# Score products in the order of the four 64x64 quadrants, with the mask added by 64x64 products

## The chip, the cores and the metric

One NeuronCore of one Trainium2 chip runs the whole kernel. The metric is device time of one execution in microseconds (us). Before the change it is 843.46 us, the median of 3 runs (843.34 to 844.27).

## What is computed

64 images of 3x96x96 are cut into 36 patches each. A linear map and a class token make 37 tokens of width 256 per image (2368 tokens). Then come one attention block with 16 heads of width 16, a gated feed-forward part of width 704, a gate network, and a mixture of 8 experts of width 1024 with two experts per token. Everything is float32. The part that the change touches is the masked score of attention:

```python
i = jnp.arange(s)[:, None]
j = jnp.arange(s)[None, :]
mask = (j <= i) & (i - j <= WINDOW_PER_SIDE)
scores = jnp.einsum('bqhd,bkhd->bhqk', q, k) * scale
scores = jnp.where(mask[None, None], scores, jnp.finfo(scores.dtype).min)
probs = jax.nn.softmax(scores, axis=-1)
out = jnp.einsum('bhqk,bkhd->bqhd', probs, v).reshape(b, s, -1)
```

With 37 tokens the window of 128 never binds, so the mask is causal alone.

## The kernel before, in words

The images go through in 4 groups of 16 (`GROUPS`, 592 tokens each). The first three groups are one loop on every engine; the fourth is written out behind it ("last"). While a group of the loop does its attention, the patches and the embedding of the next group are done in between; the last group has no next one.

Attention of a group takes 8 pairs of images, and a step `s` of `attention_steps` (line 110) lists the TensorE jobs in order: the score product of pair `s`; in some steps two value products, four patch transposes, or one embedding product (`EMBED_STEPS` = 3, 5, 7: 12 passes at line 611); the two transposes of the probabilities of pair `s-2` ("turn", line 700); and the two output products of pair `s-3` ("out", line 714). All other engines follow the same list, each in its own order:

- VectorE (from line 1223): row maximum of the scores (1229), subtraction (1231), after ScalarE's exponential the row sum (1235) and its reciprocal (1237); then in steps 3, 5, 7 the copy of an embedding (1188, 1189); then the attention output of pair `s-3` (1248), which waits for ScalarE's copy `even` (905).
- ScalarE: exponential (885), a copy of values (867) or patches (855) in early steps, copy of the transposed probabilities (896), `even` (905).
- GpSimd (from line 1032): probabilities times reciprocal (1034), then `spread_keys` for pair `s+2` (1015), which writes the buffer `kx`, two deep, that the score product reads, and in steps 2 to 6 two indirect DMAs that list tokens by expert (1025).

PSUM has 8 banks of 512 columns. Scores take banks 4 and 5 or 6 and 7 in turn, so two pairs can be under way. Every other job takes the next of banks 0 to 3 and must wait until its former content has been read (`vacant_for`).

**A score job** (lines 684 to 694). A pair has two images `j`, and 16 heads lie as 4 sets: `m` picks 8 heads out of 16 and the output partitions 64m to 64m+63; `r` picks half of those and the input partitions 64r to 64r+63. One product multiplies the 64 queries (`qT`) of image `j` with 4 heads x 37 keys of `kx`, that is 148 columns, on the 64x64 quadrant (r, m) of the array. The result of `r` is in bank b+r. Ahead of it a 128x128 product of a bf16 identity with a bf16 mask puts 0 or -1e30 into the bank, and the score products add to it. In the order of before, `r` is the outer loop:

```python
for r in range(2):
    b = ps[:, banks.bank(S, "score", i) + r, 0:8 * SEQ]
    pe.matmul(b, ident_bf[:], mask_bf[:], start=True, stop=False, skip_group_check=True)
    for m in range(DM):
        for j in range(2):
            ...
            mm = pe.matmul(b.rearrange("p (h n) -> p h n", h=4)[PITCH * m:PITCH * (m + 1), :, j * SEQ:(j + 1) * SEQ],
                           qT[64 * r:64 * r + 64, m, a:a + PITCH], kx[64 * r:64 * r + 64, i % 2, m, :, j * SEQ:(j + 1) * SEQ],
                           start=False, stop=True, skip_group_check=True)
```

A float32 product appears in the trace as two passes (two weight loads and two matmuls) and a bf16 product or a transpose as one. So a score job is 2 mask passes and 16 score passes, and a kernel run has 32 score jobs. The output products of a pair are on 32-column tiles: image 0 on input partitions 0 to 36, image 1 on 64 to 100.

`alone(pe)` (line 425) puts a semaphore increment of its own behind the waits, so that the next instruction carries none of them.

Of the kernel before, what the change touches and what calls it, by code (L numbers as in the profile page):

```python
# [29 lines left out]
SEQ = GRID * GRID + 1  # L30
D = 256
DM = D // P
# [15 lines left out]
PITCH = 64  # L48
# [180 lines left out]
def build(nc, x, tok_W, tok_b, cls_token, pos_enc, wq, wk, wv, wo, w1, w2, w3, ln1_g, ln1_b, ln2_g, ln2_b,  # L229
          gate_wi, gate_bi, gate_wo, gate_bo, exp_wi, exp_bi, exp_wo, exp_bo, const, out):  # L230
    banks = Banks()
    ctx = ExitStack()
    with ctx:
# [14 lines left out]
        ident_bf = sb("ident_bf", [P, P], BF16)  # L248
        mask_bf = sb("mask_bf", [P, 8 * SEQ], BF16)
# [102 lines left out]
        ps = ctx.enter_context(nc.psum_tensor("ps", [P, 8, 512], F32))  # L352
# [72 lines left out]
        def alone(eng):  # L425


            eng.sem_inc(waits_passed, 1)
# [131 lines left out]
        def _(pe):  # L560
# [15 lines left out]
            for k in range(PK):  # L576
                vacant_for(pe, "setup", "wt", k)
                for m in range(DM):
                    mm = pe.transpose(bank("setup", "wt", k)[:, m * P:(m + 1) * P], wnat[:, m, k * P:(k + 1) * P], ident)
# [5 lines left out]
            for m in range(DM):  # L585
                mm = pe.transpose(bank("setup", "posT", 0)[:, m * SEQ:(m + 1) * SEQ], h0[0:SEQ, 0, m * P:(m + 1) * P], ident[0:SEQ, 0:SEQ])
# [84 lines left out]
            def back(S, g, front):  # L671

                for kind, i in attention_steps(front):
                    if kind == "v":
                        values(S, g, g, i)
                        continue
                    if kind == "patch":
                        patch(S, g, g + 1, i)
                        continue
                    if kind == "embed":  # L680
                        embed(S, g, i)
                        continue
                    vacant_for(pe, S, kind, i, g=g)
                    if kind == "score":
                        pe.wait_ge(kx_ready, g * PAIRS + i + 1)
                        for r in range(2):
                            b = ps[:, banks.bank(S, "score", i) + r, 0:8 * SEQ]
                            pe.matmul(b, ident_bf[:], mask_bf[:], start=True, stop=False, skip_group_check=True)
                            for m in range(DM):
                                for j in range(2):  # L690
                                    a = (2 * i + j) * SEQ
                                    mm = pe.matmul(b.rearrange("p (h n) -> p h n", h=4)[PITCH * m:PITCH * (m + 1), :, j * SEQ:(j + 1) * SEQ],  # L692
                                                   qT[64 * r:64 * r + 64, m, a:a + PITCH], kx[64 * r:64 * r + 64, i % 2, m, :, j * SEQ:(j + 1) * SEQ],
                                                   start=False, stop=True, skip_group_check=True)
                    elif kind == "turn":
                        p, r = i // 2, i % 2
                        pe.wait_ge(probs_ready, g * PAIRS + p + 1)
                        for j in range(4):
                            src = probs[:, p % 3, (4 * r + j) * 2:(4 * r + j) * 2 + 2, :].rearrange("p a n -> p (a n)")
                            mm = pe.transpose(bank(S, kind, i)[:, j * P:(j + 1) * P], src, ident)  # L700
                    else:

                        pair, j = i // 2, i % 2
                        if i == 0:
                            all_read(pe, S, "v", range(EARLY_VALUES, PAIRS // 2), g)
                        if j == 0:
                            all_read(pe, S, "turn", (2 * pair, 2 * pair + 1), g)
                        alone(pe)
                        b = bank(S, kind, i)[:, 0:2 * 2 * SEQ].rearrange("p (m e c) -> p m e c", m=DM, e=2)
                        for m in range(DM):  # L710
                            for q in range(4):
                                r, s = q // 2, q % 2
                                pT = probsT[64 * j:64 * j + SEQ, pair % 2, r, :].rearrange("p (h n) -> p h n", h=4)
                                mm = pe.matmul(b[32 * q:32 * q + 32, m, :, :],  # L714
                                               V[64 * j:64 * j + SEQ, pair, m * P + 32 * q:m * P + 32 * q + 32],
                                               pT[:, 2 * s:2 * s + 2, PITCH * m:PITCH * m + SEQ], start=True, stop=True,
                                               skip_group_check=True)
                    filled(mm, S, kind, i)
                for kind, t in sum_steps(front):
# [6 lines left out]
                    a, n = TILES[t]  # L726
# [3 lines left out]
                    for k in range(DM):  # L730
                        mm = pe.matmul(bank(S, "wo", t)[0:n, 0:D], attnT[:, k, a:a + n], wo_s[:, k, :], start=(k == 0), stop=(k == DM - 1))  # L731
                    filled(mm, S, "wo", t)

                for i in range(2 * len(GLU)):
                    n, f = i // len(GLU), i % len(GLU)
                    if i == len(GLU):
                        turn_tiles(S, "a2", z, g, g, BATCHES[n])
                    for kind, w in (("glu", w1_s), ("up", w3_s)):
# [3 lines left out]
                        for k in range(DM):  # L742
                            mm = pe.matmul(bank(S, kind, i)[0:GLU[f], 0:HALF], w[:, k, f * P:f * P + GLU[f]], a2T[:, k, n * HALF:(n + 1) * HALF],  # L743
                                           start=(k == 0), stop=(k == DM - 1))
# [10 lines left out]
                for i in range(2 * FT):  # L755
                    n, f = i // FT, i % FT
# [645 lines left out]
```

## Time and profile before

| What | Value |
|---|---|
| median of 3 runs | 843.46 us (843.34 to 844.27) |
| span of the profiled execution, first to last instruction | 841.7 us |
| around the span (median less span) | 1.8 us |
| busy in the span: TensorE (PE) | 714.1 us, 85% |
| VectorE (DVE) / ScalarE (ACT) / GpSimd (POOL) | 362.4 / 252.2 / 239.5 us |
| mean granted TensorE clock | 0.895 of full |
| attention of the groups, us from the span's start | 82 to 130, 248 to 298, 418 to 469, 582 to 632 |

The page gives the span and no separate whole time of the profiled execution. How to read the rows: a timeline row gives start, length, engine, line, operation, output and inputs with shapes, how many instructions are merged, and in brackets the engine's idle time just before and what ended it. PE is the matmul itself and PEld the weight load. The granted clock is a share of 2.4 GHz: 1.00 is 2.4 GHz and 0.50 is 1.2 GHz.

### The profile page before, as it was taken

To read this page: it belongs to the slowest core of one execution; us is meant where nothing else is said; L and a number is where in the kernel's file an instruction comes from. 1 tells how busy PE (TensorE), PEld (TensorE's weight loads), DVE (VectorE), ACT (ScalarE), POOL (GpSimd) and SP (SyncE) were. 2 spreads that over 40 slices of the span, in tenths; PEclk is the share of its full clock that TensorE was granted. 3 is DMA by queue.
4 is the path that set the end of the run, shared out by engine and by line. 5 is a ranking of instruction groups with operands and counts; after the bars stand their busy time and mean duration, and the time that the engine had idled before them with its cause. 6 is when DMAs were issued, how large, how long until landed. Compare 5 with 4: busy or idle time off the path is not lost.

```text
span 841.7 us, 12808 instructions
## 1 busy us (share of the span) xinstructions
PE 714.1 (85%) x4273; PEld 496.5 (59%) x4273; DVE 362.4 (43%) x939; ACT 252.2 (30%) x671; POOL 239.5 (28%) x294
## 2 busy tenths in 40 slices
PE   1759899999978999999789899998997999529993
PEld 1636666667665666676556666676675667414441
DVE  1144645346545644464466444645444433302220
ACT  1323432225134422251343321612341225003320
POOL 5024752021226620112266200214652000161110
PEclk8679979999988999999889999999557999759996
DMA  9602100000021000000200000000003020513810
GB/s 260 211 1 57 30 1 2 0 30 1 0 74 45 2 2 0 30 1 1 60 2 2 1 1 30 1 0 31 2 1 101 2 99 31 200 52 118 280 24 9
DMA packets 24836, 37.75 MB, mean 45 GB/s; under 512 B 3698, under 2 KB 20269, under 8 KB 24767
## 3 DMA queue, kind: packets, MB, share of 16 engines
q1 hardware_dynamic: 20592, 34.36, 13.0%
q0 software_dynamic: 2928, 1.24, 1.0%
q10 hardware_dynamic: 1248, 1.23, 0.4%
q8 instruction: 43, 0.70, 0.4%
q14 instruction: 25, 0.20, 0.1%
HBM read 31.14 MB, written 5.68 MB: 44 GB/s over the span
## 4 chain that ended last, share of the span: by engine, by line
PE 61%; issue 16%; DVE 7%; POOL 6%; ACT 6%; DMA 2%; SPq 1%; POOLq 0%; ACTq 0%; DVEq 0%
PE ps L743 11%; PE ps L771 8%; PE ps L751 7%; PE ps L611 5%; PE ps L763 4%; PE ps L825 4%; PE ps L811 4%; PE ps L692 4%; PE ps L700 3%; POOL arena L1015 2%; PE ps L714 2%; PE ps L731 2%; ACT a1T L840 2%; PE ps L645 2%; DMA small_rows<-in_L_ffn_exp_bi 2%
## 5 line engine op out<-in xcount | busy, mean ns | idle before, releaser
L743 PE MATMUL ps<-a1T,glu_area 128*128 128x296 f32 (+1 forms) x384 | 99.4, 416 | 8.1 <-ACT a1T L840 7.6
L743 PEld LDWEIGHTS ps<-a1T,glu_area 128*128 128x128 f32 (+1 forms) x384 | 67.9, 181 | 38.1 <-ACT a1T L840 9.5
L993 POOL TENSOR_SCALAR var_eps<-mv 128x3 f32<-128x3 f32 (+1 forms) x32 | 7.4, 230 | 284.9 <-DVE mv L1127 284.9
L763 PE MATMUL ps<-a1T,gate_area 128*128 128x296 f32 x256 | 66.0, 416 | 8.9 <-ACT a1T L837 8.9
L771 PE MATMUL ps<-gate_area,hidT 128*128 128x256 f32 (+1 forms) x320 | 69.7, 379 | 0.0
L771 PEld LDWEIGHTS ps<-gate_area,hidT 128*128 128x128 f32 (+1 forms) x320 | 58.2, 182 | 10.9
L1025 POOL DMA_INDIRECT expert_lists<-tok,dest x50 | 49.2, 985 | 53.8 <-DVE tokf L1334 41.7
L763 PEld LDWEIGHTS ps<-a1T,gate_area 128*128 128x128 f32 x256 | 47.7, 190 | 25.0 <-ACT a1T L837 10.4
L1034 POOL TENSOR_TENSOR probs<-probs,share 128x592 f32<-128x592 f32 x32 | 39.1, 1222 | 81.9 <-DVE share L1237 81.8
L611 PE MATMUL ps<-hidT,WT 128*128 128x296 f32 x192 | 60.1, 473 | 1.0 <-ACT hidT L855 1.0
L751 PE MATMUL ps<-glu_area,hidT 128*128 128x256 f32 (+1 forms) x240 | 59.6, 394 | 0.0
L840 ACT ACTIVATE a1T<-ps,small 128x128 f32<-128x128 f32 (+1 forms) x80 | 28.6, 457 | 99.5 <-PE ps L569 99.5
L692 PE MATMUL ps<-arena,qT 64*64 64x148 f32 x512 | 56.3, 344 | 0.0
L611 PEld LDWEIGHTS ps<-hidT,WT 128*128 128x128 f32 x192 | 41.7, 222 | 17.3 <-issue 9.2
L751 PEld LDWEIGHTS ps<-glu_area,hidT 128*128 128x128 f32 (+1 forms) x240 | 40.3, 181 | 19.3 <-issue 13.9
L885 ACT ACTIVATE probs<-shifted 128x592 f32<-128x592 f32 x32 | 22.8, 713 | 86.2 <-DVE shifted L1231 86.2
L1015 POOL TENSOR_TENSOR arena<-kT,con 128x296 f32<-128x296 f32 x64 | 43.1, 695 | 10.3 <-ACT kT L876 10.3
L632 PE MATMUL ps<-wv_s,probsT 128*128 128x256 f32 x128 | 34.0, 418 | 13.8 <-issue 10.4
L1266 DVE SCALAR_TENSOR_TENSOR th<-th,ps 128x296 f32<-128x296 f32 (+1 forms) x48 | 22.1, 460 | 51.1 <-PE ps L743 51.1
L913 ACT ACTIVATE th<-ps 128x296 f32<-128x296 f32 (+1 forms) x48 | 20.0, 416 | 76.7 <-PE ps L743 76.7
L700 PE MATMUL ps<-con,probs 128*128 128x128 f32 x256 | 42.3, 319 | 0.2 <-ACT probsT L896 0.2
L692 PEld LDWEIGHTS ps<-arena,qT 64*64 64x64 f32 x512 | 34.8, 153 | 12.0 <-issue 6.3
(151 smaller groups left out, 1122.9 us busy)
## 6 DMA issues: line engine op xcount, KB each, us to landing
arena<-in_x SPq DMA_DIRECT2D x12, 576.0 KB, 5.7
arena<-in_L_ffn_exp_wi SPq DMA_DIRECT2D x2, 1024.0 KB, 4.8
arena<-in_L_ffn_exp_wo SPq DMA_DIRECT2D x2, 1024.0 KB, 7.5
glu_area<-in_L_ffn_exp_wi SPq DMA_DIRECT2D x2, 1024.0 KB, 4.8
glu_area<-in_L_ffn_exp_wo SPq DMA_DIRECT2D x2, 1024.0 KB, 8.2
hidT<-in_L_ffn_exp_wi SPq DMA_DIRECT2D x2, 1024.0 KB, 4.9
hidT<-in_L_ffn_exp_wo SPq DMA_DIRECT2D x2, 1024.0 KB, 7.5
gate_area<-in_L_ffn_exp_wi SPq DMA_DIRECT2D x2, 1024.0 KB, 7.7
```

The costliest lines, as they stand in the source:

```text
L611: mm = pe.matmul(bank(S, "embed", i)[:, 0:HALF], WT[:, k, m * P:(m + 1) * P], patT[:, k, n * HALF:(n + 1) * HALF], start=(k == 0), stop=(k ...
L632: mm = pe.matmul(bank(S, "v", i)[:, j * D:(j + 1) * D], a1P[:, k, a:a + P], wv_s[:, k, :], start=(k == 0), stop=(k == DM - 1))
L692: mm = pe.matmul(b.rearrange("p (h n) -> p h n", h=4)[PITCH * m:PITCH * (m + 1), :, j * SEQ:(j + 1) * SEQ], qT[64 * r:64 * r + 64, m, a:a ...
L700: mm = pe.transpose(bank(S, kind, i)[:, j * P:(j + 1) * P], src, ident)
L743: mm = pe.matmul(bank(S, kind, i)[0:GLU[f], 0:HALF], w[:, k, f * P:f * P + GLU[f]], a2T[:, k, n * HALF:(n + 1) * HALF], start=(k == 0), st ...
L751: mm = pe.matmul(bank(S, "w2", t)[0:n, 0:D], gT[0:h, f, a:a + n], w2_s[0:h, f, :], start=(f == 0), stop=(f == len(GLU) - 1))
L763: mm = pe.matmul(bank(S, "gate", i)[:, 0:HALF], gwi_s[:, k, f * P:(f + 1) * P], yT[:, k, n * HALF:(n + 1) * HALF], start=(k == 0), stop=(k ...
L771: mm = pe.matmul(bank(S, "logit", t)[0:n, 0:D], hidT[:, f, a:a + n], gwo_s[:, f, :], start=(f == 0), stop=(f == FT - 1))
L840: last = act.activation(dst[:, m, a:a + n], bank(S, job, t)[:, m * P:m * P + n], ACT.Identity, scale=small[:, scale + m:scale + m + 1], bi ...
L1015: last = pool.tensor_tensor(kx[:, i % 2, m, :, :], kT[:, m:m + 1, i * 2 * SEQ:(i + 1) * 2 * SEQ].to_broadcast([P, 4, 2 * SEQ]), con[:, C_H ...
L1025: pool.indirect_dma_start(out=lists, out_offset=bass.IndirectOffsetOnAxis(ap=dest[0:n, k, t:t + 1], axis=0), in_=tok[0:n, t:t + 1], in_off ...
L1034: pool.tensor_tensor(probs[:, s % 3, :, 0:SEQ], probs[:, s % 3, :, 0:SEQ], share[:, s % 2, :].rearrange("p (h a) -> p h a", a=1).to_broadc ...
```

## The change

Per score job, the mask is added by four products on 64x64 quadrants (identity and mask are cut to the partitions of `r`, the output to those of `m`), all four ahead of the scores. Then the eight score products go in the order image `j`, `m`, `r`, so that four successive products are on four different quadrants and the two banks alternate. A separate semaphore increment stands behind the two waits of the job. The arithmetic is the same; the passes per job are 4 + 16 where they were 2 + 16.

```diff
                     if kind == "score":
                         pe.wait_ge(kx_ready, g * PAIRS + i + 1)
+                        alone(pe)
+                        b = [ps[:, banks.bank(S, "score", i) + r, 0:8 * SEQ] for r in range(2)]
                         for r in range(2):
-                            b = ps[:, banks.bank(S, "score", i) + r, 0:8 * SEQ]
-                            pe.matmul(b, ident_bf[:], mask_bf[:], start=True, stop=False, skip_group_check=True)
                             for m in range(DM):
-                                for j in range(2):
-                                    a = (2 * i + j) * SEQ
-                                    mm = pe.matmul(b.rearrange("p (h n) -> p h n", h=4)[PITCH * m:PITCH * (m + 1), :, j * SEQ:(j + 1) * SEQ],
+                                corner = slice(PITCH * m, PITCH * (m + 1))
+                                rowg = slice(64 * r, 64 * r + 64)
+                                pe.matmul(b[r][corner, :], ident_bf[rowg, rowg], mask_bf[rowg, :], start=True, stop=False, skip_group_check=True)
+                        for j in range(2):
+                            a = (2 * i + j) * SEQ
+                            for m in range(DM):
+                                for r in range(2):
+                                    mm = pe.matmul(b[r].rearrange("p (h n) -> p h n", h=4)[PITCH * m:PITCH * (m + 1), :, j * SEQ:(j + 1) * SEQ],
                                                    qT[64 * r:64 * r + 64, m, a:a + PITCH], kx[64 * r:64 * r + 64, i % 2, m, :, j * SEQ:(j + 1) * SEQ],
                                                    start=False, stop=True, skip_group_check=True)
```

## Rows read from the trace of the kernel before

**Rows 1.** The page: the span, and busy time by engine.

```profile
span 841.7 us, 12808 instructions
PE 714.1 (85%) x4273; PEld 496.5 (59%) x4273; DVE 362.4 (43%) x939; ACT 252.2 (30%) x671; POOL 239.5 (28%) x294
```

**Rows 2.** Windows in attention: last group, third group (busy per engine, then clock).

```profile
590.00:632.00 42.00, 40.65 (x428) 28.17 (x428) 19.93 (x40) 15.12 (x31) 24.75 (x28) 0.50 0.01 2
452.00:469.00 17.00, 14.94 (x272) 11.25 (x272) 8.40 (x23) 8.32 (x17) 9.48 (x10) 1.00 0.01 1
```

**Rows 3.** Timeline, one step of the last group on TensorE (1.2 GHz).

```profile
601.98 0.43 PE L688 MATMUL ps<-mask_bf,ident_bf 128*128 128x296 bf16 x1
603.52 0.43 PE L688 MATMUL ps<-mask_bf,ident_bf 128*128 128x296 bf16 x1
...
605.07 1.97 PE L700 MATMUL ps<-con,probs 128*128 128x128 f32 x8
...
606.97 0.85 PE L714 MATMUL ps<-probsT,arena 37*32 37x74 f32 x32
607.75 0.43 PE L688 MATMUL ps<-mask_bf,ident_bf 128*128 128x296 bf16 x1
```

**Rows 4.** Timeline, score job of pair 6, second group (2.4 GHz), and what follows.

```profile
282.46 0.30 PE L688 MATMUL ps<-mask_bf,ident_bf 128*128 128x296 bf16 x1
283.37 0.30 PE L688 MATMUL ps<-mask_bf,ident_bf 128*128 128x296 bf16 x1
284.26 1.09 PE L700 MATMUL ps<-con,probs 128*128 128x128 f32 x8
```

**Rows 5.** Timeline in very narrow windows: the first score passes of one half-job.

```profile
602.33 0.52 PE L692 MATMUL ps<-arena,qT 64*64 64x148 f32 x2
602.63 0.46 PE L692 MATMUL ps<-arena,qT 64*64 64x148 f32 x2
602.88 0.47 PE L692 MATMUL ps<-arena,qT 64*64 64x148 f32 x2
```

**Rows 6.** Timeline, output products at 1.2 GHz: image 0 alone, then both images.

```profile
600.14 0.72 PE L714 MATMUL ps<-probsT,arena 37*32 37x74 f32 x16
612.75 0.85 PE L714 MATMUL ps<-probsT,arena 37*32 37x74 f32 x32
```

**Rows 7.** Timeline, step of the last group on the other engines.

```profile
610.97 0.77 DVE L1229 TENSOR_REDUCE top<-ps 128x16 f32<-128x592 f32 x1 [1.68 <-PE ps L692]
614.48 1.19 POOL L1034 TENSOR_TENSOR probs<-probs,share 128x592 f32<-128x592 f32 x1 [0.86 <-DVE share L1237]
614.57 0.50 DVE L1248 SCALAR_TENSOR_TENSOR attnT<-ps,con,even 128x74 f32<-128x74 f32 x2 [0.18 <-ACT even L905]
618.41 0.97 POOL L1025 DMA_INDIRECT expert_lists<-tok,dest  x1 [0.30 <-issue]
```

**Rows 8.** Timeline, waits of TensorE in attention: second and last group.

```profile
253.20 0.47 PE L600 MATMUL ps<-con,xp 96*128 96x96 f32 x3 [0.25 <-ACT arena L867]
261.67 0.30 PE L688 MATMUL ps<-mask_bf,ident_bf 128*128 128x296 bf16 x1 [1.81 <-POOL arena L1015]
264.58 3.82 PE L611 MATMUL ps<-hidT,WT 128*128 128x296 f32 x7
287.70 3.26 PE L611 MATMUL ps<-hidT,WT 128*128 128x296 f32 x12
292.49 0.72 PE L714 MATMUL ps<-probsT,arena 37*32 37x74 f32 x32 [0.65 <-DVE h0T L1189]
590.29 0.41 PE L688 MATMUL ps<-mask_bf,ident_bf 128*128 128x296 bf16 x1 [2.56 <-POOL arena L1015]
```

**Rows 9.** Timeline, first group: pair 6 to the outputs behind the embedding.

```profile
109.89 0.30 PE L688 MATMUL ps<-mask_bf,ident_bf 128*128 128x296 bf16 x1
117.48 5.51 PE L611 MATMUL ps<-hidT,WT 128*128 128x296 f32 x12
123.86 0.82 PE L714 MATMUL ps<-probsT,arena 37*32 37x74 f32 x32
```

## The prediction, before the change had run

> **What bounds the kernel now.** I read the page first, then the windows of each attention stage, the timeline of one step in each, and last the waits of TensorE there. The page shows TensorE busy for 714.1 of 841.7 us [rows 1], so an edit to its work can count, but only where TensorE is what the next step waits for. A share over the whole span does not say that; the stages do.
>
> In the last group's attention TensorE is busy for 40.65 of 42.00 us at a granted clock of 0.50, that is 1.2 GHz [rows 2]. A step there is one score job, two transposes and two output jobs back to back: from 601.98 to 607.75, 5.77 us, of which the score job holds 601.98 to 605.07, 3.09 us [rows 3]. So TensorE is the bound there. In the groups of the loop the clock is mostly 2.4 GHz (1.00 in the window of the third group, with 14.94 of 17.00 us busy [rows 2]); a score job takes 282.46 to 284.26, 1.80 us [rows 4], and TensorE has short waits: for GpSimd's keys ahead of pair 3 (1.81 us), for VectorE's copy of an embedding ahead of outputs (0.65 us) [rows 8]. There the path goes in turn through TensorE and VectorE, and only some of the eight jobs lie on it.
>
> **Inside a score job.** Half a job (one mask product, eight passes) takes 601.98 to 603.52, 1.54 us at 1.2 GHz, and 0.91 us at 2.4 GHz [rows 3, 4]. The passes run in pairs: two start together at 602.33, two at 602.63, two at 602.88 [rows 5], and a fourth pair follows; the spacing of 0.25 us is 148 columns at 2 cycles each. So the two passes of one product already go side by side, and a new pair waits for the last. The third pair goes to the other output half (`m` = 1) and starts no sooner for it. I read this as: 64 input partitions give room to 128 columns of weights at a time, two passes of 64, on whichever quadrant. But the other 64 partitions stand idle all the while.
>
> **Do the two halves of the partitions work side by side?** The output products answer it: image 0 (partitions 0 to 36) alone has 16 passes in 0.72 us, and both images (0 to 36 and 64 to 100) have 32 passes in 0.85 us [rows 6]. The second 16 cost 0.13 us more, so they ran beside the first, into another bank, as the score jobs would.
>
> **The change, part by part.**
>
> The *order* lets both halves run at once. Each has four pairs to do as before, so eight pairs in the time of four.
>
> The *mask* was two products, each ahead of its half. Now it is four 64-column products, two per half. With room for two of 64 columns per half all four go in the time of one; if one at a time, they need one slot of about 0.25 us more (0.12 at 2.4 GHz), and in the worst order two. I take the first, being nearest to rows 5. That the array no longer changes between 128x128 and 64x64 in the middle of a job (602.33 less 601.98 is 0.35 us, where the columns alone need 0.25) can only help; I leave it out.
>
> So a **job costs what half a job cost: 1.54 us cold, 0.91 us warm; it saves 1.55 and 0.90 us.** Lower bound, if four quadrants run at once: two pair slots fewer, 1.54 less 2 x 0.25 = 1.04 us (about 0.65 warm). Upper bound, if nothing runs side by side: 3.09 plus two mask slots, 3.6 us.
>
> The *added increment* stands on TensorE behind the two waits, with the mask's weight load and all later jobs queued behind it. The output jobs have the same one, and it is not seen: they begin at 606.97, 0.07 us ahead of the modelled end of the transposes (605.07 plus 1.97), and the score job, which has none, also begins 0.07 us ahead of the end of the outputs (606.97 plus 0.85) [rows 3]. It is run while earlier passes stream. Only where a job really waits, six jobs on the path, that cover is gone: 0 to 0.18 us each (a hand-over in rows 7 has 0.18), I take 0.5 us in all.
>
> **What of it lies on the path, first three groups.** Four of eight jobs:
> - Pair 0: its exponential stands ahead of ScalarE's copy of values (line 867), for which the patches wait until 253.20 [rows 8], and these hold the pixels and the rest. 0.90.
> - Pair 3: it waits for keys that come out of pair 1's chain, which hangs on those pixels, not on scores 1 and 2. Those two are hidden. Behind pair 3 comes an embedding on TensorE itself, so its saving counts: 0.90 in the first group; in the second and third the job takes 261.67 to 264.58, 2.91 us, as the clock falls in it, and half is 1.45.
> - Pairs 4 and 6: VectorE's chain runs from them to the next; 0.90 each. Pairs 5 and 7 are hidden: pair 7 ends at 287.70, where the embedding starts, and the outputs at 292.49 still wait 0.65 us for VectorE [rows 8]. So VectorE's chain is late next in these steps.
> - In the first group the clock is down around pair 7, the embedding takes 117.48 to about 123.0 (5.51) and TensorE is the bound [rows 9]; pair 7 counts, 1.55.
>
> Sum: 0.90 x 4 + 1.55 = 5.15; 0.90 x 3 + 1.45 = 4.15, twice, 8.3.
>
> **Last group.** Pair 0 counts 0.90, since the keys of pair 2 hang on it (wait of 2.56 us at 590.29 [rows 8]). Pairs 2 and 3, from 590.29 to 601.98, are TensorE's: 2 x 1.55 = 3.1. Then GpSimd becomes the bound: in steps 2 to 6 it has probabilities, keys and two DMAs, 614.48 to 618.41 plus 0.97, 4.90 us [rows 7], with a hand-over 5.0, where TensorE would need 5.77 less 1.55 = 4.22 and VectorE 614.57 plus 0.50 less 610.97 = 4.10. So three steps (pair 4 to 7) shrink from 5.77 to 5.0, 2.3 us, and not by 1.55 each. Pair 7 leads the tail on TensorE: 1.5. Sum 7.8.
>
> Total 5.15 + 8.3 + 7.8 - 0.5 = 20.75 us. The profiled span of 841.7 would be 820.95; with the 1.8 us around it, against the median of 843.46, **822.7 us**. A measurement of this kernel can tell about 0.2%, 1.7 us, from no change.
>
> **Rivals.**
>
> *Four quadrants at once.* Against it stands the third pair of rows 5, on another quadrant and no sooner; but in that order both quadrants take the same input partitions, and the weights are loaded one after another, so the row does not settle it. A job would be 0.5 us shorter cold and 0.25 warm: 3 x 4 x 0.25 + 2 x 0.25 (cold shares) + about 2 in the last group, where GpSimd hides most, 5.5 more: 817. The Trainium skill, "TensorEngine Tiling (Array Packing)", Key Properties, states that tiles operate independently and can load weights and multiply in parallel, with four tiles in the 64x64 mode; by it this rival is the forecast. No row here shows four at once for 64-column passes. Chance 0.18.
>
> *The clock (the rival that ends slower).* Shorter score jobs leave TensorE with less work between embeddings. In the second and third groups it stays at 2.4 GHz from pair 4 on; in the first, with the same mix, it fell, and the stretch from pair 6 to the outputs behind the embedding took 109.89 to 123.86, 13.97 us [rows 9], against 282.46 to 292.49, 10.03 us [rows 4, 8]. A fall costs 3.9 us now, 3.3 with pair 7 halved. If the clock falls behind pair 3 in every group and stays down to the end of attention, that is five falls more, 16.5 us, plus three rounds of transposes and outputs in the tail, about 2 us a group, 6: 22.5 against a gain of 20.75, about 845. It decides from some six such falls on. For it speaks that the last group, with no embedding, is cold throughout [rows 2]; against it, that embeddings are dense and unchanged, and that the last group fell only behind a wait of 2.56 us. The Trainium skill, "TensorE: Matmul & The Clock Gate", HAM oscillation, states that gaps between bursts send the clock back to half rate and that each burst then starts cold; by it this change, which makes gaps longer, loses part of its gain. Chance of the whole 0.07; one or two more falls are likelier, and lie in my range (826 to 830).
>
> *No side-by-side work.* If alternating banks or in-order issue serialise the halves, the job stays near 3.1 to 3.6 us and the time is 843 to 848. Rows 6 speak against it. Chance 0.06. That the change does something else than it says: 0.01.
>
> **How the numbers follow.** Forecast 0.68, four quadrants 0.18, clock 0.07, serial 0.06, other 0.01. The likeliest gives 822.7. Its own range, with the second mask slot (17 jobs x about 0.15 = 2.5), up to two falls (6.6) and a part of the hidden jobs coming out (3), is 820 to 832. Down it takes in the four quadrants with some margin, 815; up a third fall, 836. Faster by over 0.2%: the first two, and a little of the third, 0.87; within 0.2%: part of the serial and clock cases, 0.05; slower 0.08.
>
> **What would show it.** Right: a score job of about 1.5 us at 1.2 GHz and 0.9 at 2.4 in the timeline, passes starting in fours (two per half) 0.25 us apart; in the last group steps of about 5.0 us with TensorE waiting for GpSimd; in the loop's groups the outputs still waiting for VectorE behind embeddings. Wrong: passes starting in eights (four quadrants); pairs still alone (serial); windows between embeddings at 0.50 where they were at 1.00 (clock); or the last group's steps still bound by TensorE.

## The result, and the profile after

The changed kernel takes 814.95 us (median of 4 runs, 812.69 to 816.47), the kernel before in the same comparison 843.74 us (4 runs, 843.34 to 844.27). The ratio is 0.9658 with an interval of 0.9639 to 0.9678: **28.8 us faster**, where 20.75 were forecast. The sign and most of the places were right, the size was not: the stated range was 815 to 836 us, and the time lies just below its lower end.

The page of the kernel after, against [rows 1]: TensorE lost 43 us of busy time, the span 27.0.

```profile
span 814.7 us, 12960 instructions
...
PE 670.9 (82%) x4337; PEld 474.2 (58%) x4337; DVE 362.9 (45%) x939; ACT 251.8 (31%) x671; POOL 239.7 (29%) x294
```

The profiled execution took 816.47 us, the slowest of the four; its trace is read below all the same, and a difference of a few us between versions of the new job is not taken for an effect.

**One score job.** Timeline of TensorE, a job at 1.2 GHz in the last group (590.84) and one at 2.4 GHz in the second (264.59). L692 is the mask, L697 the scores, L705 the transposes, L719 the outputs.

```profile
590.84 0.46 PE L692 MATMUL ps<-mask_bf,ident_bf 64*64 64x296 bf16 x4 [1.43 <-issue]
591.06 1.23 PE L697 MATMUL ps<-arena,qT 64*64 64x148 f32 x16
592.22 1.97 PE L705 MATMUL ps<-con,probs 128*128 128x128 f32 x8
594.12 0.85 PE L719 MATMUL ps<-probsT,arena 37*32 37x74 f32 x32
595.78 0.46 PE L692 MATMUL ps<-mask_bf,ident_bf 64*64 64x296 bf16 x4 [0.82 <-issue]
...
264.59 0.32 PE L692 MATMUL ps<-mask_bf,ident_bf 64*64 64x296 bf16 x4
264.71 0.71 PE L697 MATMUL ps<-arena,qT 64*64 64x148 f32 x16
265.36 1.09 PE L705 MATMUL ps<-con,probs 128*128 128x128 f32 x8
```

From the first mask to the transposes it is 1.38 us cold and 0.77 us warm, where it was 3.09 and 1.80 [rows 3, 4]. The four masks start as one group. The scores start in fours, as these narrow windows (30 ns at 591.15 and at 591.40) show: four passes under way in the first, eight in the second.

```profile
591.06 0.49 PE L697 MATMUL ps<-arena,qT 64*64 64x148 f32 x4
...
591.06 0.74 PE L697 MATMUL ps<-arena,qT 64*64 64x148 f32 x8
```

The sixteen passes start in four groups, at 591.06, 591.30, 591.55 and 591.80 (two of the windows are shown). Before they started in twos, 0.25 us apart [rows 5]. So both halves of the partitions now run at once, and starts in fours are the sign that the prediction gave for its likeliest case.

Starts in fours do not say *which* passes run together. The prediction took them for the two passes of one product, side by side on one quadrant. A later stage of the kernel before speaks against that. Its products L825 are float32 with 64-column weights too, on all 128 input partitions, and they all add to one result on the same 64 output partitions (the two passes of a score product also add to one result). At a granted clock of 1.00, sixteen of their passes took 3.67 us:

```profile
763.94 3.67 PE L825 MATMUL ps<-arena,qk 128*64 128x256 f32 x16
...
763.90:767.60 3.70, 3.70 (x18) 2.17 (x18) 0.00 (x0) 0.17 (x1) 0.00 (x0) 1.00 0.00 0
```

A pass has 256 columns, which at 2 cycles a column (as in [rows 5]) are 0.213 us; sixteen one after another are 3.4 us, in twos 1.7. So these passes went one at a time, although by that reading two of 64 columns would have had room. One pass at a time on each quadrant, with all four quadrants at work, gives starts in fours as well and fits this row too. No kernel here keeps a score job to a single quadrant, so for the scores themselves this stays open. A job takes four start slots by either reading.

**The stages.** Windows of attention in the four groups, from the first mask to the first output projection. After the length come the busy times of PE, PEld, DVE, ACT and POOL, the granted clock, and the DMA share and rate. Before:

```profile
78.98:130.11 51.13, 46.41 (x535) 33.45 (x533) 28.50 (x58) 23.48 (x68) 27.74 (x30) 0.90 0.10 25
248.42:298.51 50.09, 44.72 (x534) 32.30 (x532) 28.41 (x58) 22.79 (x64) 27.69 (x30) 0.93 0.10 25
418.67:469.23 50.56, 44.97 (x535) 32.24 (x532) 28.74 (x58) 22.77 (x64) 27.70 (x30) 0.93 0.01 1
582.26:632.76 50.50, 46.12 (x473) 31.76 (x472) 24.55 (x48) 17.58 (x34) 27.08 (x30) 0.57 0.01 2
```

After:

```profile
79.24:125.94 46.70, 36.83 (x550) 28.39 (x549) 29.93 (x58) 23.38 (x67) 27.77 (x30) 0.93 0.11 27
245.93:289.33 43.40, 36.48 (x550) 28.46 (x549) 28.13 (x58) 23.15 (x66) 27.76 (x30) 0.92 0.12 29
409.55:453.16 43.61, 36.65 (x549) 28.63 (x548) 28.12 (x58) 22.93 (x65) 27.76 (x30) 0.92 0.01 2
566.27:607.13 40.86, 29.08 (x490) 22.41 (x489) 24.16 (x48) 17.39 (x34) 27.15 (x30) 0.75 0.01 2
```

| Stage | gain, us | forecast |
|---|---|---|
| first group's attention | 4.4 | 5.15 |
| from there to the second group's | -1.7 (projection at 1.2 GHz) | 0 |
| second group's attention | 6.7 | 4.15 |
| third group's attention | 6.95 | 4.15 |
| last group's attention | 9.65 | 7.8 |
| all the rest | 1.0 | 0 |
| sum | 27.0 | 21.25, less 0.5 for the increments |

**Where a loop group gained more.** The same stretch, pair 3 to pair 4 of the second group, on TensorE. L611 is an embedding. Before (the job that opens it at 261.67 stands in [rows 8]):

```profile
264.58 5.34 PE L611 MATMUL ps<-hidT,WT 128*128 128x296 f32 x12
269.76 1.04 PE L700 MATMUL ps<-con,probs 128*128 128x128 f32 x8
271.03 0.72 PE L714 MATMUL ps<-probsT,arena 37*32 37x74 f32 x32 [0.23 <-ACT probsT L896]
271.69 0.30 PE L688 MATMUL ps<-mask_bf,ident_bf 128*128 128x296 bf16 x1
```

After:

```profile
258.39 0.46 PE L692 MATMUL ps<-mask_bf,ident_bf 64*64 64x296 bf16 x4 [0.45 <-POOL arena L1020]
258.60 0.88 PE L697 MATMUL ps<-arena,qT 64*64 64x148 f32 x16
259.41 3.26 PE L611 MATMUL ps<-hidT,WT 128*128 128x296 f32 x12
```

The stretch ended at 264.59 with the next mask, after 6.20 us, where it took 10.02. The job brings 1.89 of that and the *unchanged* embedding 2.08, since it runs at 2.4 GHz. These windows tell why (the clock stands third from the right): the clock is down just once in either group. Before:

```profile
262.10:268.70 6.60, 6.60 (x26) 4.29 (x25) 2.80 (x5) 0.81 (x2) 5.04 (x6) 0.50 0.02 3
268.90:299.50 30.60, 27.79 (x417) 20.75 (x417) 15.37 (x38) 13.06 (x26) 16.89 (x19) 1.00 0.01 2
```

After:

```profile
252.30:258.90 6.60, 5.96 (x52) 4.94 (x56) 4.50 (x8) 4.03 (x16) 3.72 (x5) 0.50 0.34 89
259.10:289.60 30.50, 25.85 (x441) 19.91 (x434) 18.02 (x44) 14.08 (x28) 22.21 (x24) 1.00 0.02 2
```

Before it fell in pair 3's job, behind the wait for keys, and slowed an embedding that nothing hides. After it falls ahead of that, in the patches and pair 2's job, which end in a wait for keys in any case (0.45 us of it is left, of 1.81), and is up again when the embedding starts. The other three parts of the group gained about what was forecast: with pairs 0, 3, 4, 6 and the projection starting at 248.42, 261.67, 271.69, 282.46 and 298.51 before, and at 245.93, 258.39, 264.59, 274.30 and 289.33 after, they gained 0.79, 1.06 and 1.02 us, against 0.90 each.

**The last group** is no longer cold throughout (0.75, was 0.57), and TensorE waits in it. GpSimd in the step that holds the job of 590.84 (L1039 probabilities, L1020 keys, L1030 token lists):

```profile
588.26 1.21 POOL L1039 TENSOR_TENSOR probs<-probs,share 128x592 f32<-128x592 f32 x1
589.42 1.32 POOL L1020 TENSOR_TENSOR arena<-kT,con 128x296 f32<-128x296 f32 x2
590.90 1.00 POOL L1030 DMA_INDIRECT expert_lists<-tok,dest  x1 [0.17 <-issue]
592.21 0.97 POOL L1030 DMA_INDIRECT expert_lists<-tok,dest  x1 [0.31 <-issue]
593.20 1.21 POOL L1039 TENSOR_TENSOR probs<-probs,share 128x592 f32<-128x592 f32 x1
```

From 588.26 to 593.20 it is without a pause, 4.94 us, and TensorE's step is as long (590.84 to 595.78) with idle time ahead of the next mask. The forecast said 5.0 us and GpSimd as the bound.

### The profile page after: what moved, and what is told of

Its sections match the earlier page's. It is cut to its first block, busy times and chain, and to the rows that moved or that the text cites. A ratio compares the mean times of both kernels' runs of the same rounds, so it can differ in the third digit from the quotient of the medians.

```text
span 814.7 us, 12960 instructions
## 1 busy us (share of the span) xinstructions
PE 670.9 (82%) x4337; PEld 474.2 (58%) x4337; DVE 362.9 (45%) x939; ACT 251.8 (31%) x671; POOL 239.7 (29%) x294
## 4 chain that ended last, share of the span: by engine, by line
PE 57%; issue 17%; POOL 9%; DVE 7%; ACT 7%; DMA 2%; SPq 1%; POOLq 0%; ACTq 0%; DVEq 0%
PE ps L748 12%; PE ps L776 8%; PE ps L756 7%; PE ps L611 5%; PE ps L768 4%; PE ps L830 4%; PE ps L816 4%; POOL arena L1020 3%; ACT a1T L845 2%; PE ps L736 2%; PE ps L645 2%; PE ps L719 2%; DMA small_rows<-in_L_ffn_exp_bi 2%; POOL qk L1011 1%; PE ps L705 1%
## 5 line engine op out<-in xcount | busy, mean ns | idle before, releaser
L1030 POOL DMA_INDIRECT expert_lists<-tok,dest x50 | 49.3, 986 | 53.6 <-DVE tokf L1339 41.5
L1039 POOL TENSOR_TENSOR probs<-probs,share 128x592 f32<-128x592 f32 x32 | 39.4, 1231 | 58.2 <-DVE share L1242 57.8
L611 PE MATMUL ps<-hidT,WT 128*128 128x296 f32 x192 | 54.6, 440 | 2.3 <-ACT probsT L901 1.1
L611 PEld LDWEIGHTS ps<-hidT,WT 128*128 128x128 f32 x192 | 38.0, 203 | 16.3 <-issue 4.4
L1020 POOL TENSOR_TENSOR arena<-kT,con 128x296 f32<-128x296 f32 x64 | 43.1, 696 | 10.3 <-ACT kT L881 10.3
L1271 DVE SCALAR_TENSOR_TENSOR th<-th,ps 128x296 f32<-128x296 f32 (+1 forms) x48 | 22.1, 460 | 51.1 <-PE ps L748 51.1
L705 PE MATMUL ps<-con,probs 128*128 128x128 f32 x256 | 41.6, 315 | 1.1 <-ACT hidT L860 0.7
L928 ACT ACTIVATE qk<-ps,gate_exp_bias 128x296 f32<-128x296 f32 x64 | 32.9, 514 | 21.7 <-PE ps L768 11.2
L705 PEld LDWEIGHTS ps<-con,probs 128*128 128x128 f32 x256 | 33.9, 161 | 8.1 <-issue 4.3
```

The source lines that it names most:

```text
L611: mm = pe.matmul(bank(S, "embed", i)[:, 0:HALF], WT[:, k, m * P:(m + 1) * P], patT[:, k, n * HALF:(n + 1) * HALF], start=(k == 0), stop=(k ...
L928: act.activation(ex[:, i % 3, :], bank(S, "gate", i)[:, 0:HALF], ACT.Exp, bias=gate_exp_bias[:, f:f + 1])
L1020: last = pool.tensor_tensor(kx[:, i % 2, m, :, :], kT[:, m:m + 1, i * 2 * SEQ:(i + 1) * 2 * SEQ].to_broadcast([P, 4, 2 * SEQ]), con[:, C_H ...
L1030: pool.indirect_dma_start(out=lists, out_offset=bass.IndirectOffsetOnAxis(ap=dest[0:n, k, t:t + 1], axis=0), in_=tok[0:n, t:t + 1], in_off ...
L1039: pool.tensor_tensor(probs[:, s % 3, :, 0:SEQ], probs[:, s % 3, :, 0:SEQ], share[:, s % 2, :].rearrange("p (h a) -> p h a", a=1).to_broadc ...
```

## The experiments

Twelve kernels ran, each beside the kernel before on the same chip (its median was 843.83 to 844.35 us there). Diffs are against the kernel after unless said otherwise, and are shortened to the lines that matter.

**What makes the halves run side by side: the order of the scores or the shape of the mask?**

*order_only*: the new order, but the mask by two 128x128 products, both ahead of the scores.

```diff
                         for r in range(2):
-                            for m in range(DM):
-                                corner = slice(PITCH * m, PITCH * (m + 1))
-                                rowg = slice(64 * r, 64 * r + 64)
-                                pe.matmul(b[r][corner, :], ident_bf[rowg, rowg], mask_bf[rowg, :], start=True, stop=False, skip_group_check=True)
+                            pe.matmul(b[r], ident_bf[:], mask_bf[:], start=True, stop=False, skip_group_check=True)
```

> New order of the score products, but the mask as two 128x128 products ahead of them. If the order is what counts (the two halves of the input partitions work side by side), a job needs one more mask slot and one change of shape than the changed kernel: about 1.75 us at 1.2 GHz and 0.95 at 2.4 instead of 1.38 and 0.76; most of the 28.8 us stays, 818 to 824. If the saved change between 128x128 and 64x64 were the cause, little stays: 838 or more.

Measured: 821.95 us, ratio 0.9744 (0.9706 to 0.9782), a job 1.03 us warm and 1.78 cold. As expected: most of the gain without the small masks, 22.4 us. From mask to scores it now took 590.17 to 590.75, 0.58 us, where the small masks take 0.22.

*mask_only*: small masks, but in the old places and the old order, one half after the other. As an edit of the kernel before (the increment behind the waits is there too):

```diff
 for r in range(2):
     b = ps[:, banks.bank(S, "score", i) + r, 0:8 * SEQ]
-    pe.matmul(b, ident_bf[:], mask_bf[:], start=True, stop=False, skip_group_check=True)
+    rowg = slice(64 * r, 64 * r + 64)
+    for m in range(DM):
+        pe.matmul(b[PITCH * m:PITCH * (m + 1), :], ident_bf[rowg, rowg], mask_bf[rowg, :], start=True, stop=False, skip_group_check=True)
     for m in range(DM):
         for j in range(2):
```

> Masks as 64x64 products, but each pair of them in its old place ahead of its half, and the scores in the old order. If the order counts: a job keeps its eight pairs in a row and saves only the changes of shape, some 0.1 us per half: 838 to 842. If the change of shape counts: near 820.

Measured: 818.4 us, ratio 0.9689 (0.965 to 0.9727), a job 0.98 us warm and 1.69 cold. **A miss, and the one that taught most.** The scores were in the old order, and yet the halves ran together. TensorE's timeline:

```profile
589.31 0.46 PE L691 MATMUL ps<-mask_bf,ident_bf 64*64 64x296 bf16 x2 [1.24 <-issue]
589.53 0.51 PE L695 MATMUL ps<-arena,qT 64*64 64x148 f32 x2
589.57 0.45 PE L691 MATMUL ps<-mask_bf,ident_bf 64*64 64x296 bf16 x2
589.78 1.29 PE L695 MATMUL ps<-arena,qT 64*64 64x148 f32 x14
```

The masks of the second half (589.57) stand in the program behind all eight score passes of the first, but start when two of them have. So TensorE starts a product for an idle part of the array while earlier ones still wait for theirs. If the order is not what kept the halves apart before, the 128x128 mask between them must be. Two kernels tested that.

*barrier*: mask_only, and one 128x128 product of two columns between the halves; the mask overwrites what it writes. As an edit of mask_only:

```diff
     rowg = slice(64 * r, 64 * r + 64)
+    if r == 1:
+        pe.matmul(b[:, 0:2], ident_bf[:], mask_bf[:, 0:2], start=True, stop=True, skip_group_check=True)
     for m in range(DM):
```

> The kernel with 64x64 masks in their old places and the old order (818.4 us), plus one 128x128 bf16 product of 2 columns between the halves of a job, whose result the second half's masks overwrite. It adds 32 products of 2 columns. If a 128x128 product keeps the halves apart, the job is again about as long as before (1.7 us at 2.4 GHz, 3.0 at 1.2) and the time 838 to 844. If it is only the time of the large mask products that counted, the time stays at 818 to 822.

Measured: 842.92 us, ratio 0.9997 (0.9973 to 1.0021), a job 1.73 us warm and 2.97 cold. As expected: two columns take away the whole gain, 24.5 us against mask_only. The increment behind the waits is in this kernel too, and it is no slower than the kernel before (843.83 us beside it), so the increment costs nothing that shows.

```profile
606.53 0.46 PE L693 MATMUL ps<-mask_bf,ident_bf 64*64 64x296 bf16 x2
606.77 1.25 PE L697 MATMUL ps<-arena,qT 64*64 64x148 f32 x8
607.96 0.19 PE L691 MATMUL ps<-mask_bf,ident_bf 128*128 128x2 bf16 x1
608.07 0.46 PE L693 MATMUL ps<-mask_bf,ident_bf 64*64 64x296 bf16 x2
608.32 1.25 PE L697 MATMUL ps<-arena,qT 64*64 64x148 f32 x8
```

The small product starts only behind the first half's eight passes, about when they end, and the second half only behind it. It writes the second half's bank, which the first half does not use, so a shared bank is not what it waits for. Whether the change of shape empties the array, or a product on all partitions just has to wait for both halves, these runs don't separate. The Trainium skill, "TensorEngine Tiling (Array Packing)", Key Properties, states that changing the tiling mode drains TensorE; by that rule the old mask in the middle would have been seen beforehand as the barrier. This run agrees with it (818.4 to 842.92), without telling it from the other reading.

*halves_in_turn*: all small masks ahead, scores in the order r, m, j, that is the old one.

```diff
-for j in range(2):
+for r in range(2):
     for m in range(DM):
-        for r in range(2):
+        for j in range(2):
```

> All four 64x64 masks ahead as in the changed kernel, then all products of the first half of the partitions and then all of the second. If TensorE starts a pass only in program order, the halves go one after the other: a job of about 2.4 us at 1.2 GHz, and 828 to 834. If it looks ahead in its queue past passes that wait for their half (as rows 6 let one suspect), the second half starts about one slot late: about 1.6 us, 815 to 820.

Measured: 814.37 us, ratio 0.9661 (0.9616 to 0.9705), a job 0.84 us warm and 1.44 cold: the second case, and somewhat better than expected. Its first passes also start in fours (from 590.63, the next four by 590.99). The order of the scores is worth 0.06 to 0.07 us a job and nothing that the time shows.

*two_quadrants*: order m, j, r, so that four successive products stay on the two quadrants of one m.

```diff
-for j in range(2):
-    for m in range(DM):
+for m in range(DM):
+    for j in range(2):
         for r in range(2):
```

> As the changed kernel, but the order is output half m, image j, partition half r: successive products alternate between the halves of the partitions and stay on one output half for two images. If a half of the partitions has room for two 64-column passes wherever they lie, nothing changes: 1.38 and 0.76 us a job, 813 to 817. If four different quadrants in turn are needed (weights of one load while another runs), the job grows towards 1.8 us and the time to 820 or more.

Measured: 814.11 us, ratio 0.9649 (0.9609 to 0.9689), a job 0.82 us warm and 1.44 cold. As expected: visiting all four quadrants in turn is not what pays.

**Which jobs lie on the path?** Three kernels have the new job in some places and the old one, behind an `else`, in all others. The condition is this in pairs_1257; in pairs_0346 the numbers are (0, 3, 4, 6), and in last_only it is `S == "last"`:

```diff
+if S == "loop" and i in (1, 2, 5, 7):
     alone(pe)
     b = [ps[:, banks.bank(S, "score", i) + r, 0:8 * SEQ] for r in range(2)]
     ...
+else:
+    for r in range(2):
+        b = ps[:, banks.bank(S, "score", i) + r, 0:8 * SEQ]
+        ...
```

> The new score job only for pairs 1, 2, 5 and 7 of the three groups of the loop, the old one elsewhere. If the prediction's reading of the path holds, these jobs are hidden, apart from pair 7 where the clock is down: gain 0 to 3 us, 841 to 844. If every job counts: half of the loop's gain, 832 or less.

Measured: 844.74 us, ratio 1.0013 (0.9988 to 1.0037). Twelve jobs are shorter, and no gain can be told from zero, at the low end of what was expected. In the second group the trace shows where the time went: behind the embedding at 287.43 the outputs wait for VectorE's copy, now 1.11 us (0.65 in [rows 8]).

```profile
286.24 0.68 PE L698 MATMUL ps<-arena,qT 64*64 64x148 f32 x16
287.43 3.26 PE L611 MATMUL ps<-hidT,WT 128*128 128x296 f32 x12 [0.51 <-ACT probsT L912]
290.53 1.04 PE L716 MATMUL ps<-con,probs 128*128 128x128 f32 x8
292.67 0.72 PE L730 MATMUL ps<-probsT,arena 37*32 37x74 f32 x32 [1.11 <-DVE h0T L1205]
```

> The new score job only for pairs 0, 3, 4 and 6 of the loop's groups, the old one elsewhere. If these lie on the path, the job saves 1.03 us each at 2.4 GHz (measured in the changed kernel), 12 in all, and what the clock gives or takes: 827 to 833. If every job counts alike: about 835.

Measured: 825.44 us, ratio 0.9797 (0.975 to 0.9844), 18.4 us. The places are right, the amount is not: 12 jobs of 1.03 us are 12.4, and the time is below the expected 827 to 833. In this trace the embedding behind pair 3 of the second group takes 4.15 us (5.34 before), and attention takes 45.8, 45.6 and 45.6 us in the three loop groups (51.13, 50.09 and 50.56 before). That is 14.8 us of 18.1 by the trace. Most of the rest lies behind the second and third groups, where twelve passes of the output projection run at full clock, 2.86 us each time (4.50 and 4.54 before).

> The new score job only in the last group. Forecast of the prediction for this part 7.8 us; the trace of the changed kernel has 9.6 for its attention: 833 to 836, with steps of 4.9 to 5.0 us set by GpSimd while it lists tokens.

Measured: 832.75 us, ratio 0.9887 (0.9839 to 0.9936), 11.1 us, a little more than expected; its last group takes 40.73 us, like that of the kernel after. With pairs_0346 (18.4) and pairs_1257 (none) the parts add up to about the 28.8 us of the whole change.

**Is the rest the clock?** Kernels with idle products that keep TensorE occupied in its waits.

*fill_before* (an edit of the kernel before):

```diff
+for _ in range({("loop", 3): 10, ("last", 2): 14}.get((S, i), 0)):
+    pe.matmul(ps[:, banks.bank(S, "score", i), 0:8 * SEQ], ident_bf[:], mask_bf[:], start=True, stop=True, skip_group_check=True)
 pe.wait_ge(kx_ready, g * PAIRS + i + 1)
```

> The kernel before, with idle products (128x128, bf16, written where the mask overwrites them) ahead of two waits for keys: 10 ahead of pair 3 in each loop group, 14 ahead of pair 2 in the last. They fill the waits of 1.81 and 2.56 us behind which the clock stood at 1.2 GHz. Theory (about a third of the change's gain is the clock: the embedding behind pair 3 took about 5.2 us and takes 3.26 after, and the last group was at 1.2 GHz throughout): with the wait filled, that embedding runs at 2.4 GHz in two groups, and the last group's steps fall from 5.77 us to GpSimd's 5.0, so 843 goes to 832 to 839. Rival (the clock falls a little later all the same, or the fillers only delay): 842 to 848.

Measured: 832.73 us, ratio 0.9871 (0.9852 to 0.9889). With more work on TensorE the *old* kernel is 11.5 us faster. Windows of attention in its second, third and last group, the clock third from the right:

```profile
249.60:296.50 46.90, 42.78 (x545) 31.34 (x543) 28.26 (x58) 22.82 (x64) 27.66 (x30) 1.00 0.11 27
416.70:463.60 46.90, 42.84 (x544) 31.32 (x542) 28.26 (x58) 22.78 (x64) 27.70 (x30) 1.00 0.01 2
576.70:623.80 47.10, 42.77 (x487) 29.61 (x485) 24.55 (x48) 17.58 (x34) 27.07 (x30) 0.69 0.01 2
```

In the second and third groups the clock does not fall any more, and they take 46.9 us instead of 50.1 and 50.6: the fall behind the wait for keys costs 3.2 to 3.7 us a group. The last group took 47.1 us for 50.5. The first group keeps its own fall, which comes later, and takes 51.1 us as before; its third embedding is still cold:

```profile
118.06 5.81 PE L611 MATMUL ps<-hidT,WT 128*128 128x296 f32 x12
```

*fill_after* (the product is the same one):

```diff
+for _ in range({("loop", 3): 8, ("last", 2): 20, ("last", 4): 8, ("last", 5): 8, ("last", 6): 6}.get((S, i), 0)):
+    pe.matmul(ps[:, banks.bank(S, "score", i), 0:8 * SEQ], ident_bf[:], mask_bf[:], start=True, stop=True, skip_group_check=True)
 pe.wait_ge(kx_ready, g * PAIRS + i + 1)
```

> The kernel after, with idle products ahead of pair 3 in each loop group (8) and of pairs 2, 4, 5 and 6 in the last (20, 8, 8, 6). Theory (GpSimd sets the steps of the last group, 4.94 us each whatever TensorE's clock; behind pair 3 the embedding is at 2.4 GHz already): 811 to 816, no difference that can be told from the kernel after. Rival (the clock still holds the last group back): 806 to 810.

Measured: 812.0 us (811.26 to 812.38), ratio 0.9629 (0.9611 to 0.9647). Windows of its second and last group:

```profile
241.02:284.40 43.38, 35.00 (x558) 27.00 (x557) 27.98 (x58) 23.28 (x66) 27.71 (x30) 1.00 0.12 29
560.87:601.90 41.03, 30.59 (x531) 22.90 (x531) 24.16 (x48) 17.45 (x34) 27.16 (x30) 0.88 0.01 2
```

Both are as in the kernel after (43.40 and 40.86) though the clock is higher (1.00 and 0.88 for 0.92 and 0.75): what is left of cold time there costs nothing that shows. Its interval and that of the kernel after overlap. In its profile the first group is 3.5 us shorter (43.2), with less cold time, which is also the group in which the profiles of the other versions with the new job differ most (43.2 in two_quadrants, 46.2 in halves_in_turn).

**Is GpSimd the bound of the last group?**

*lists_early*: the token lists leave the steps; four tiles go ahead of them in the loop groups and two in the last, the others behind pair 7 (the waits that stand ahead of the first list move with it and are left out here).

```diff
+early = NT - 1 if front else 2
+for t in range(early):
+    list_tile(t)
 for s in range(PAIRS):
     ...
-    if 2 <= s < 2 + NT:
-        list_tile(s - 2)
+for t in range(early, NT):
+    list_tile(t)
```

> The kernel after, with GpSimd's token lists of steps 2 to 6 issued outside the steps: 4 tiles ahead of them in the loop groups, 2 in the last, the rest behind pair 7. Theory (in the last group GpSimd with two lists a step of about 1 us each is the bound at 4.94 us a step): those steps fall to about 4.2 us at 1.2 GHz (TensorE) and less at 2.4, 3 to 5 us in all, so 809 to 812. Rival one (TensorE or VectorE sets those steps already): 814 to 816. Rival two (the lists ahead of the steps delay the first keys, or those behind them the gathers of the tail, by as much): 814 to 820.

Measured: 813.18 us (812.11 to 815.98), ratio 0.9644 (0.9615 to 0.9674). Windows of the three steps from pair 4 to pair 7, of the kernel after and of this one:

```profile
581.39:595.78 14.39, 10.01 (x186) 7.72 (x181) 9.18 (x19) 6.09 (x13) 12.98 (x15) 0.68 0.02 3
```

```profile
581.52:592.56 11.04, 7.55 (x186) 5.66 (x181) 7.99 (x17) 4.74 (x10) 7.43 (x9) 1.00 0.01 1
```

GpSimd was busy for 12.98 of 14.39 us; without the lists the steps take 11.04, so it was the bound there. The clock rose as well (0.68 to 1.00), but clock alone does not shorten these steps: fill_after has more of it and the same last group. The last two steps take 4.29 and 4.01 us, with TensorE waiting, near the 4.10 us that the prediction had for VectorE's chain. But little of the 3.35 us reaches the end, and the time misses the expected 809 to 812. The tail takes 12.51 us instead of 11.35: TensorE waits 1.91 us in it for ScalarE's copy, up to 597.35. The lists behind pair 7 do not hold it there, since they start only at 599.33, and GpSimd itself waits for VectorE until 597.98. The output projection starts 2.06 us earlier by the trace (605.07 for 607.13) and runs partly at 1.2 GHz (sixteen passes in 6.66 us, 5.38 in the kernel after), and the stage two further on starts at 644.6 in both. Next to the spread of the two kernels the time is the same.

*lists_early_fill*: lists_early with the loop of fill_after, cut to two places.

```diff
+for _ in range({("loop", 3): 8, ("last", 2): 20}.get((S, i), 0)):
```

> As the one with the lists outside the steps, and with idle products ahead of pair 3 in each loop group (8) and of pair 2 in the last (20). Theory: with GpSimd no longer the bound of the last group's steps, TensorE is, and its clock counts there: 1 to 3 us less than without the fillers, 807 to 811. Rival (VectorE's chain of about 4.1 us a step is next, or the clock is up in any case): the same as without the fillers.

Measured: 815.97 us (815.49 to 820.71), ratio 0.969 (0.9654 to 0.9726). A miss. Its last group is the shortest of all (37.04 us against 40.86), but the second group takes 45.65 us, where lists_early without the idle products has 43.47. Of that, 1.1 us lie ahead of pair 3, whose job comes behind eight idle products at 1.2 GHz (1.89 us), and the rest at the end of attention, where the clock falls again; behind it, twelve passes of the output projection take 5.38 us (2.86 in pairs_0346). Where a fall lands is not steered by filling one wait.

No version beat the kernel after by more than these measurements tell apart.

## Why the prediction was right and wrong

**Right: what the job becomes, and the path.** Both halves run at once (starts in fours), GpSimd is the next bound of the last group at 5.0 us a step (4.94), pairs 1, 2, 5 and 7 are hidden (pairs_1257: no change), and VectorE is late next behind embeddings. The 1.55 us for pair 7 of the first group are not seen, though: pairs_1257 has that job too. At full clock on both sides the second group takes 46.9 us (fill_before) and 43.3 to 43.4 us (fill_after): the new job itself is worth 3.5 to 3.6 us a group. That this equals four jobs of 0.90, as the sum had it, is in part luck: a job saves 1.03, so some of it is lost in other waits. The added increments show nowhere; the 0.5 us for them was too much.

**The step that failed: the clock stood in the sum as a possible loss alone.** "A fall costs 3.9 us now" was used for falls that might be added. That the falls already there, behind the wait of 1.81 us in two loop groups and of 2.56 us in the last [rows 8], could move or go was not costed, though the prediction's own rows had an embedding cold there. The sum left the cold embedding behind pair 3 as it was. It came to run at full clock, which gave 2.08 us in the second group and is most of the 2.5 to 2.8 us beyond the forecast in each of the two groups. fill_before shows the same from the other side: without the fall the old kernel's groups are 3.2 to 3.7 us shorter. The rival in which shorter jobs make for more cold time went the other way: the mean granted clock rose from 0.895 to 0.908. In the first group the profiled execution did lose: the gain was 4.4 us for 5.15, and 1.7 were given back right behind it.

The Trainium skill, "TensorE: Matmul & The Clock Gate", HAM oscillation, has gaps between bursts send the clock back to half rate. The traces agree in that the falls of the later groups stand behind waits, and that filling those took them away or shortened them (fill_before, 11.5 us). The first group's fall before fits less well: the longest wait shortly ahead of it is 0.66 us (at 109.17). And this change made several waits longer, and the time cold on the path got less, since what counts is which work a fall lands on.

**Mis-sized: the job.** It saves 1.03 us warm and 1.71 cold, not 0.90 and 1.55. The prediction had named the reason and left it out as something that "can only help": from the small masks to the first scores it takes 0.22 us cold and 0.12 warm, where from the 128x128 mask it took 0.35 cold [rows 3, 5] and 0.23 warm (271.69 to 271.92). In the last group, with fewer steps at 1.2 GHz as well, the gain was 9.65 us for 7.8. Pairs 0, 3, 4, 7 and the projection start at 582.26, 595.13, 601.98, 619.30 and 632.76 before and at 566.27, 576.54, 581.39, 595.78 and 607.13 after: 2.60 for 2.45 up to pair 3, 2.00 for 1.55 in the next step, 2.93 for 2.3 in the three steps that GpSimd sets, 2.11 for 1.5 in the tail.

The lower end of the range, 815, had been set for passes that start in eights. They do not, so that the measured time comes so near to it is luck.

**Wrong without harm to the sum: the cause.** "The *order* lets both halves run at once" does not hold. The order alone is worth nothing measurable once the small masks stand ahead (halves_in_turn 814.37, two_quadrants 814.11); the small mask alone brings 26 us of 28.8 (mask_only). What kept the halves apart was a 128x128 product between them. Moving it ahead of both halves (order_only, 821.95) or making it 64x64 (mask_only, 818.4) takes it out of the way. The large masks ahead with the scores in the old order were not run. That the forecast of the job came near is luck to this extent: the change did both things at once.

The reading of [rows 5] under it, that the two passes of one product go side by side on one quadrant, is not borne out by L825 above, where 64-column passes on one set of output partitions go one at a time. The rival of four quadrants at once was given starts in eights because it built on that reading. With one pass on each quadrant the four quadrants do work at once, in fours, and the job costs what the forecast said.

Left open: the mechanism by which a 128x128 product is a barrier; which passes of a score job run together; why one kernel's runs spread by several us (the kernel after over 3.8; the kernel before over 0.9 beside it, but over 2.8 to 7.1 in the other comparisons, more than the 1.7 us that the prediction said could be told from no change; where the clock falls is the likeliest reason, only argued); and why VectorE's copy of 8 columns ahead of an embedding took 1.97 us at 97.38 in the one profile, where it took 0.11 at 97.48 before.

## What to carry to other kernels

Look for the one product of another shape between products on separate parts of the array before reordering anything: two columns of 128x128 cost nearly the whole gain here. Cost the clock in both directions: list which work each cold stretch covers now, and ask whether the change moves it onto hidden or onto exposed work. And test "order" and "shape" by separate kernels, since a change that does both explains neither.

## What was not expected of the hardware

- TensorE starts products for an idle part of the array ahead of earlier ones that wait for theirs: in mask_only the second half's masks start at 589.57, with six earlier score passes not yet started, and in halves_in_turn the old order costs only 0.06 to 0.07 us a job.
- Two-column 128x128 products between the halves: 818.4 to 842.92 us.
- Sixteen float32 passes over four 64x64 quadrants take four start slots of about 0.25 us at 1.2 GHz, in all three orders of the scores; on a single set of 64 output partitions the passes go one at a time (L825, sixteen in 3.67 us at full clock).
- More TensorE work made the old kernel faster: ten and fourteen idle products in two waits, 844.28 to 832.73 us.
